# Six chunks' raw rows turned, and their gate logits made, inside the scan's last chunk

## The edit

The gate matrix gets its column means subtracted once at the start, by a matmul with a tile of 1/D and a VectorE subtraction. With it, (x - mean) @ gate is x @ centred gate, so raw rows of X can be turned and multiplied before their statistics exist; the row factor is multiplied onto the logits afterwards by VectorE (`scaled`), and the bias is added (`offset`). Turns and logits of chunks 0 to 4 and the turns of chunk 5 take the EARLY slots of the last chunk (`ROWS_AT`), with PE writing and ScalarE copying. The turns of chunk 6 stand ahead of the MLP's first step, the logits of 5 and 6 ahead of hT, and chunk 7 is turned and multiplied in two halves behind the MLP. The first choice now takes 28 tiles, the second 4. Chunk 7's normalized rows are made by ScalarE in the second `route` and stored there.

```diff
             V.memset(mhalf, -0.5)
+            if x_dram is not None:
+                V.memset(ones[:, :], 1.0 / D).then_inc(mean_set, 1)
+                dve.wait_ge(mean_ok, 1)
+                V.tensor_tensor(C["gate"][:, :, :], C["gate"][:, :, :],
+                                PS[:, 6, 0:EXPERTS].unsqueeze(1).to_broadcast([P, DK, EXPERTS]), ALU.subtract).then_inc(centred, 1)
...
-            if x_dram is not None:
+            if x_dram is None:
+                for a in range(CTT):
+                    last = nc.scalar.activation(xn[:, 0, a, :], X[:, TT - CTT + a, :], ACT.Identity,
+                                                scale=C["late"][:, 0, a:a + 1], bias=C["late"][:, 1, a:a + 1])
+                last.then_inc(xn_ok, 1)
+            else:
...
+            if x_dram is not None:
+                pe.wait_ge(mean_set, 1)
+                for k in range(DK):
+                    last = nc.tensor.matmul(PS[:, 6, 0:EXPERTS], ones[:, :], C["gate"][:, k, :], start=(k == 0), stop=(k == DK - 1))
+                last.then_inc(mean_ok, 1)
+                pe.wait_ge(centred, 1)
...
+        ROWS_AT = {
+            ("T", 0): (0, 0), ("T", 1): (0, 1), ("x", 0): (0, None), ("x", 1): (1, 0), ("c", 0): (1, 1), ("x", 2): (1, None),
+            ("c", 1): (2, 0), ("x", 3): (2, 1), ("c", 3): (2, None), ("c", 2): (3, 0), ("z", 0): (3, 1), ("xp", 0): (3, None),
+            ("dt", 0): (4, 0), ("dt", 1): (4, 1), ("z", 1): (4, None), ("z", 2): (5, 0), ("z", 3): (5, 1),
+        }
...
-        CHOSEN = [slice(0, 4 * CTT), slice(4 * CTT, TT)]
+        CHOSEN = [slice(0, 7 * CTT), slice(7 * CTT, TT)]
...
-                if EARLY[p][engine] == n and has_front:
-                    front(p, k + 1, 1 - par)
+                if EARLY[p][engine] == n:
+                    if has_front:
+                        front(p, k + 1, 1 - par)
+                    else:
+                        rows(p)
...
+            def rows_turned(c, d, into):
+                wait_read(pe, c, ("pj", 0), ("pj", 1))
+                for t in range(CTT):
+                    last = nc.tensor.transpose(into[:, t * P:(t + 1) * P], X[:, c * CTT + t, d * P:(d + 1) * P], C["ident"][:, :])
+                return last
+
+            def logits(c, into):
+                for t in range(CTT):
+                    for d in range(DK):
+                        last = M(into[:, t * EXPERTS:(t + 1) * EXPERTS], r_turned(c)[:, d, t * P:(t + 1) * P], C["gate"][:, d, :],
+                                 start=(d == 0), stop=(d == DK - 1))
+                return last
+
+            def rows(p):
+                if p not in ROWS_AT:
+                    return
+                c, d = ROWS_AT[p]
+                wait_free(p, MCH)
+                if d is None:
+                    wait_read(pe, MCH, *[q for q in ROWS_AT if ROWS_AT[q] in ((c, 0), (c, 1))])
+                    last = logits(c, bank(p, MCH))
+                else:
+                    last = rows_turned(c, d, bank(p, MCH))
+                last.then_inc(written(p, MCH), 1)
+
+            def between(p):
+                if p == ("g", 2):
+                    for d in range(DK):
+                        last = rows_turned(6, d, PS[:, R_T[6] + d, :])
+                    last.then_inc(r_T, 1)
+                elif p == ("hT", 0):
+                    wait_read(pe, MCH, ("z", 2), ("z", 3))
+                    logits(5, PS[:, R_L[5], :]).then_inc(r_l, 1)
+                    pe.wait_ge(r_xT, 1)
+                    logits(6, PS[:, R_L[6], :]).then_inc(r_l, 1)
...
-            def rows_turned(c):
-                pe.wait_ge(r_xn, c + 1)
-                if c >= 2:
-                    pe.wait_ge(r_xT, c - 1)
+            run(pe, turn, front, back, lambda: None, between)
+            for h in range(2):
+                wait_read(pe, MCH - 1, ("pj", h))
+                if h == 0:
+                    pe.wait_ge(r_l, 2)
                 for d in range(DK):
-                    for t in range(CTT):
-                        last = nc.tensor.transpose(PS[:, R_T[c % 2] + d, t * P:(t + 1) * P], r_rows(c, t)[:, d * P:(d + 1) * P], C["ident"][:, :])
+                    for t in range(2):
+                        last = nc.tensor.transpose(PS[:, R_T[7] + h, (2 * d + t) * P:(2 * d + t + 1) * P],
+                                                   X[:, 7 * CTT + 2 * h + t, d * P:(d + 1) * P], C["ident"][:, :])
                 last.then_inc(r_T, 1)
-
-            def logits(c):
-                pe.wait_ge(r_xT, c + 1)
-                if c >= 2:
-                    pe.wait_ge(r_lg_ok, c - 1)
-                for t in range(CTT):
+            for h in range(2):
+                pe.wait_ge(r_xT, h + 2)
+                for t in range(2):
                     for d in range(DK):
-                        last = M(PS[:, R_L[c % 2], t * EXPERTS:(t + 1) * EXPERTS], r_turned(c)[:, d, t * P:(t + 1) * P], C["gate"][:, d, :],
-                                 start=(d == 0), stop=(d == DK - 1))
-                last.then_inc(r_l, 1)
-
-            def between(p):
-                if p == ("hT", 0):
-                    rows_turned(0)
-                    rows_turned(1)
-                    logits(0)
-                    rows_turned(2)
-                    logits(1)
-                    logits(2)
-                elif p == ("fc", 0):
-                    rows_turned(3)
-                elif p == ("pj", 0):
-                    logits(3)
-
-            run(pe, turn, front, back, lambda: None, between)
-            rows_turned(4)
-            rows_turned(5)
-            logits(4)
-            rows_turned(6)
-            logits(5)
-            logits(6)
-            rows_turned(7)
-            logits(7)
+                        last = M(PS[:, R_L[7], (2 * h + t) * EXPERTS:(2 * h + t + 1) * EXPERTS],
+                                 xrT[:, h, (2 * d + t) * P:(2 * d + t + 1) * P], C["gate"][:, d, :], start=(d == 0), stop=(d == DK - 1))
+            last.then_inc(r_l, 1)
...
+            def rows(p):
+                if p not in ROWS_AT:
+                    return
+                c, d = ROWS_AT[p]
+                wait_written(act, p, MCH)
+                if d is None:
+                    act.wait_ge(yz_ok, 2 * (MCH - 1))
+                    F(r_lg[:, c * CTT:(c + 1) * CTT, :], bank(p, MCH)[:, 0:CTT * EXPERTS].rearrange("p (t e) -> p t e", e=EXPERTS),
+                      ACT.Copy).then_inc(read(p, MCH), 1)
+                else:
+                    F(r_turned(c)[:, d, :], bank(p, MCH), ACT.Copy).then_inc(read(p, MCH), 1)
...
-            run(act, turn, front, back, lambda: None)
-            for n, ts in enumerate(CHOSEN):
+            def exponentials(n):
                 act.wait_ge(r_shift, n + 1)
-                F(r_lg[:, ts, :], r_lg[:, ts, :], ACT.Exp).then_inc(r_exp, 1)
+                F(r_lg[:, CHOSEN[n], :], r_lg[:, CHOSEN[n], :], ACT.Exp).then_inc(r_exp, 1)
+
+            def between(p):
+                if p == ("fc", 0):
+                    exponentials(0)
+
+            run(act, turn, front, back, lambda: None, between)
+            for h in range(2):
+                act.wait_ge(r_T, h + 2)
+                F(xrT[:, h, :], PS[:, R_T[7] + h, :], ACT.Copy).then_inc(r_xT, 1)
+            exponentials(1)
...
-                G_.tensor_tensor(r_rstd[:, ts], r_rstd[:, ts], mhalf[:, :, :].rearrange("p a b -> p (a b)")[:, 0:ts.stop - ts.start],
+                G_.tensor_tensor(r_rstd[:, ts] if n < 2 else C["late"][:, 0, :], r_rstd[:, ts], mhalf[:, :, :].rearrange("p a b -> p (a b)")[:, 0:ts.stop - ts.start],
                                  ALU.pow).then_inc(r_pow, 1)
 
             def between(p):
                 if p == ("v", 0):
                     power(0)
-                elif p == ("xa", 1):
                     power(1)
...
             power(2)
+            gp.wait_ge(r_pow, 3)
+            G_.tensor_tensor(C["late"][:, 1, :], r_mean[:, GROUPS[2]], C["late"][:, 0, :], ALU.mult).then_inc(r_pow, 1)
...
             def normal_rows(c):
-                dve.wait_ge(r_pow, 1 if c < 4 else 2 if c < 7 else 3)
+                dve.wait_ge(r_pow, 1 if c < 4 else 2)
                 for a in range(CTT):
                     t = c * CTT + a
-                    last = V.tensor_scalar(r_rows(c, a), tile(c, a), r_mean[:, t:t + 1], r_rstd[:, t:t + 1], ALU.subtract, ALU.mult)
+                    last = V.tensor_scalar(r_rows(c, a), tile(c, a), r_mean[:, t:t + 1], r_rstd[:, t:t + 1], ALU.add, ALU.mult)
                 last.then_inc(r_xn, 1)
 
-            def turned(c):
-                dve.wait_ge(r_T, c + 1)
-                if c >= 2:
-                    dve.wait_ge(r_l, c - 1)
-                V.tensor_copy(r_turned(c), PS[:, R_T[c % 2]:R_T[c % 2] + DK, :]).then_inc(r_xT, 1)
-
-            def take_logits(c):
-                dve.wait_ge(r_l, c + 1)
-                V.tensor_tensor(r_lg[:, c * CTT:(c + 1) * CTT, :], PS[:, R_L[c % 2], 0:CTT * EXPERTS].rearrange("p (t e) -> p t e", e=EXPERTS),
```

(101 more changed lines are left out.)

## What the kernel has to compute

```python
def ffn(h):                                   # h = layernorm(x); 8 experts, top 2, capacity 640 per choice
    logits = h @ gate_w.T + gate_b
    topk_prob, topk_idx = top_k(softmax(logits), 2)
    ...                                       # rows gathered per expert, two matmuls with relu, weighted sum
def attn(h):                                  # h = layernorm(x)
    h = h + mamba(rmsnorm(h))                 # scan along time, 512 channels x 16 states
    h = h + square(relu(rmsnorm(h) @ c_fc_w.T)) @ c_proj_w.T
    return h
x = x + 0.5 * ffn(layernorm(x))
x = x + attn(layernorm(x))
x = x + 0.5 * ffn(layernorm(x))               # layernorm(x) = (x - mean) / sqrt(var + 1e-5)
```

## Where the time went without the edit

| | before |
|---|---|
| measured, median of 3 runs | 2034.54 us (2029.64 to 2038.21) |
| profiled execution: time, span | 2036.66 us, 2034.8 us |
| PE busy | 1683.6 us (83%) |
| DVE busy | 1650.2 us (81%) |
| ACT busy | 972.4 us (48%) |
| POOL busy | 1313.3 us (65%) |
| DVE scans, L1560, 448 + 64 | mean 1273 ns in the larger group |

### Profiler output for the unedited kernel

The page is one execution under the profiler, slowest core; times in us unless marked ns, Lnnn a source line. Parts: engine busy times, 40 slices in busy tenths (PEclk is TensorE's granted clock), DMA queues, the critical chain, the costliest instruction groups (busy, mean ns, idle before and its releaser), DMA issues. The chain is left out here.

```text
span 2034.8 us, 31072 instructions
## 1 busy us (share of the span) xinstructions
PE 1683.6 (83%) x10790; PEld 1390.1 (68%) x10792; DVE 1650.2 (81%) x2910; ACT 972.4 (48%) x1586; POOL 1313.3 (65%) x822
## 2 busy tenths in 40 slices
PE   5279999995777798989888898987586289999996
PEld 5179999995345556656565656555475189999996
DVE  5857767665499999999999999999983867767765
ACT  2423333331356676766766676675621423333321
POOL 1246656456387788888888888888830446555555
PEclk8589999997888898998999899997876589999998
DMA  6344344342544434454444444444420534343431
GB/s 210 105 100 102 89 85 95 75 80 33 183 136 145 147 131 157 135 157 137 156 140 151 138 152 143 159 128 156 140 70 31 184 81 101 85 85 85 90 70 24
DMA packets 161115, 237.58 MB, mean 117 GB/s; under 512 B 29498, under 2 KB 85424, under 8 KB 160432
## 3 DMA queue, kind: packets, MB, share of 16 engines
q1 hardware_dynamic: 130224, 198.84, 30.7%
q0 software_dynamic: 30720, 36.53, 11.0%
HBM read 202.57 MB, written 38.34 MB: 118 GB/s over the span
## 5 line engine op out<-in xcount | busy, mean ns | idle before, releaser
L1466 POOL TENSOR_TENSOR m_dB<-m_DTU,m_BC 128x1024 f32<-128x1024 f32 x256 | 603.3, 2362 | 152.4 <-DVE m_HS L1560 78.9
L1560 DVE TENSOR_TENSOR_SCAN PS<-PS,m_ST,m_dB 128x512 f32<-128x512 f32 x448 | 553.2, 1273 | 25.8 <-POOL m_dB L1466 25.1
L1239 ACT ACTIVATE PS<-m_DT,m_A 128x512 f32<-128x512 f32 x512 | 332.0, 681 | 205.4 <-DVE m_ST L1576 205.2
L1190 PEld LDWEIGHTS PS<-keep_ident,m_G 128*128 128x128 f32 x2048 | 255.5, 151 | 170.5 <-issue 74.5
L1190 PE MATMUL PS<-keep_ident,m_G 128*128 128x128 f32 x2048 | 295.6, 291 | 68.1 <-POOL m_G L1455 43.5
L1567 DVE TENSOR_TENSOR m_G<-PS,m_BC 128x512 f32<-128x512 f32 x448 | 298.1, 673 | 0.0
L612 PE MATMUL PS<-e_xh,e_wh 128*128 128x256 f32 x1008 | 290.8, 288 | 0.0
L669 ACT ACTIVATE e_hh<-e_u 128x512 fp32r<-128x512 f32 x252 | 156.4, 633 | 271.0 <-DVE e_u L725 267.9
L612 PE MATMUL PS<-e_xl,e_wh 128*128 128x256 f32 x1008 | 285.1, 283 | 0.0
L612 PE MATMUL PS<-e_xh,e_wl 128*128 128x256 f32 x1008 | 285.0, 283 | 0.0
L630 PE MATMUL PS<-e_wh,e_hh 128*128 128x256 f32 x1008 | 280.8, 279 | 0.0
(11 more groups left out here) (237 smaller groups left out, 3048.4 us busy)
## 6 DMA issues: line engine op xcount, KB each, us to landing
m_BC<-bc_rows SPq DMA_DIRECT2D x512, 256.0 KB, 3.8
layer_raw<-w SPq DMA_DIRECT2D x64, 512.0 KB, 3.8
keep_X<-x SPq DMA_DIRECT2D x4, 1024.0 KB, 9.3
xrows<-r_xn SPq DMA_DIRECT2D x8, 512.0 KB, 4.6
sums<-keep_X SPq DMA_DIRECT2D x4, 1024.0 KB, 11.2
out<-keep_X SPq DMA_DIRECT2D x4, 1024.0 KB, 11.5
keep_X<-sums SPq DMA_DIRECT2D x3, 1024.0 KB, 13.4
e_xin<-xrows,e_gix POOLq DMA_INDIRECT x160, 3.2
```

Source lines behind the costliest of these rows:

```text
L1190: last = M(PS[:, B_Y + j, ts], G[:, n % NG, j, ts], C["ident"][:, :], is_transpose=True, start=False, stop=(s == DS - 1 and a == CTT - 1))
L1239: return nc.scalar.activation(out, in_, func, **kw)
L1466: G_.tensor_tensor(dB[:, s % 2, :, :], DTU[:, es, :], BC[:, s % NBC, 0:1, :].to_broadcast([P, 2, CT]), ALU.mult).then_inc(dB_ok, 1)
L1560: V.tensor_tensor_scan(HS[:, :] if on_pool(n, j) else state(n, j), state(n, j), dB[:, s % 2, j, :], ST[:, s, e:e + 1], ALU.mult, ALU.add). ...
```

## Expected

VectorE was taken to limit the scan, with PE's queue delaying hT behind it. Savings of 7 us before the last join and 24 behind it, less 1 in the last chunk, made 30 us: 2005 us, range 1997 to 2014.

## Timing with the edit

Faster: a run takes 1.5% less time than it did.

| | before | after |
|---|---|---|
| measured, median of 4 runs | 2033.85 us (2029.64 to 2038.21) | 2006.74 us (1999.26 to 2017.58) |
| ratio after to before, 95% interval | | 0.9852 (0.9819 to 0.9885) |
| profiled execution: time, span | 2036.66, 2034.8 us | 1999.26, 1997.4 us |
| PE, DVE busy | 1683.6, 1650.2 us | 1666.9, 1641.7 us |
| ACT, POOL busy | 972.4, 1313.3 us | 981.8, 1312.9 us |

The kernel got 27.1 us faster (1.5%). The runs of one kernel scatter by up to 20 us, and the profiled execution of the changed kernel is the fastest of its four, so the two spans lie 37.4 us apart.

A forecast was written before the change was run, and what follows sets the result against it.

The forecast's parts named there:

- The tail behind the last join: Last join to the end of the choice: only chunk 7 left, 33.2 us down to 9.5, saving 24 us.
- 3.6 us of logits behind chunk 7's last copy: Behind the last join: two halves of chunk 7's logits on PE take 3.6 us of the 9.5 us left.
- PE's queue ahead of hT: Behind the scan: only logits of chunks 5 and 6 precede hT, which starts 6 us earlier; last join 1542.5 to 1535.5.
- the turn of chunk 3: In the MLP ahead of fc: this turn is gone, saving about 1 us.
- The last chunk of the scan: Turned rows and logits take over empty preparation slots, PE and ScalarE no fuller than in earlier chunks; charged 1 us.
- The feared stall of the ring of two PSUM banks: Last scan chunk: VectorE waits about 1.1 us in each of 32 steps for decays; end at 2040 us; slower 0.02.
- the first choice as gone from the tail: Behind the last join: only chunk 7 is left, with about 18 operations on 32 columns and an exponential, 4.2 us.
- What was called off the path: Chunk 7's store moves into the second routing, off its ScalarE and DMA path; centring falls into the first wait for x.

## Looking back

### Why the prediction was right

The prediction said 2005 us, 30 less than before; the kernel takes 2006.74 (4 runs each, 27.1 us less; 32.4 us in the traces by the stretches that the change touches, from the last chunk of the scan to the end of the choice). **The main cause is where the turns and gate logits of chunks 0 to 6 stand.** In the kernel before, chunks 4 to 6 stood between the last join of the MLP and the choice, and chunks 0 to 2 ahead of hT (the transposed rows that the MLP's first matmuls need) in PE's queue; most of that work now runs in slots of the scan's last chunk in which PE and ScalarE had nothing. With this work moved back behind the scan, and with it the first exponential and the split of the choice, but raw rows, the centred gate and chunk 7's short path kept, the kernel took 2034.16 us, 0.9975 of the kernel before (interval 0.994 to 1.001), and the touched stretches were 28.4 us longer than in the changed kernel, of 32.4 us in all.

**The tail behind the last join.** Predicted: from 33.2 to 9.5 us, 24 saved. Measured in the traces: to 7.4, 25.8 saved. With only chunks 4 to 6 put back behind the join, and the choice for their 12 tiles with them, it took 26.4 us, 19.0 of these 25.8 (2028.66 us in all). The other 6.8 us are left for chunk 7's own shorter path and the first choice, finished before the join; no variant separates the two. The prediction put 3.6 us of logits behind chunk 7's last copy. They took 1.95 us (16 matmuls), at a granted clock of 1.00 where the old tail's last logits took 3.58 at 0.50, and the first half of them ran beside that copy. They were not even the last thing waited for: the row factor from GpSimd came at 1534.6 us, 0.6 later. For these reasons the tail's saving was sized 2 us too small.

**PE's queue ahead of hT.** Predicted: hT about 1 us behind hr (the normalized rows that it is made of) instead of 7.5, and the scan's end to the last join 7 us shorter. Measured: hT 0.1 us behind hr, and 8.1 us shorter. With chunks 0 to 2 alone put back ahead of hT, hT came 8.6 us behind hr and this stretch was 7.9 us longer (2016.61 us in all), so the mechanism is shown. The two logits that stayed took 1.85 and 1.93 us instead of 3.6 and fit wholly into the wait for hr.

The 8.1 us are a sum with terms that the prediction left out, and part of the agreement is luck. The wait for PE gave 7.4 us. Another 2.4 us came from the MLP's first steps: from the end of the scan to the end of the second output projection it took 14.2 us before and 11.8 after, with the same instructions, at a granted clock of 0.51 and 1.00 in the first 6 us. The six traces fall into two groups here. The three kernels that turn chunk 6 on PE right ahead of the MLP took 11.8 us in each case, at 1.00; the three that do not took 14.2 to 14.7, at 0.50 to 0.51. In the last 2 us of the scan PE was busy for 1.6 us in the first group and for 0.7 in the second. No variant moved the turns of chunk 6 alone, so that they keep the clock up is the reading that fits all six traces, not one shown by itself. Against this, hr came 1.2 us later behind that projection, as GpSimd's power for the 12 tiles of chunks 4 to 6 (2.41 us) now stands ahead of chunk 7's factor; and from hT to the join it took 0.5 us more, though the turn of chunk 3, 1 us by the prediction, is gone from it.

**The last chunk of the scan.** Charged 1 us; it is 1.5 us longer (115.7 against 114.2), and VectorE stood idle in it for 3.5 us against 1.9. The feared stall of the ring of two PSUM banks, in which VectorE would wait 1.1 us in each of 32 steps, did not come: VectorE runs 24 scans in 40 us as before. The variants bear out a small price: 113.5 and 113.9 us with none or half of the chunks in the scan, 115.3, 115.7 and 116.6 with four to six. The last two have the same instructions in this stretch, so 1 us is scatter.

**A step that the prediction did not name: the exponential of the first choice.** It moved from behind the MLP's last copy to ahead of the first fc (the MLP's first matmuls). Moved back alone, it kept VectorE waiting 21.07 us, the tail was 10.7 us longer and the kernel took 2016.0 us. The prediction counted the first choice as gone from the tail without saying that this hangs on ScalarE's order. The three moves cost 7.9, 19.0 and 10.7 us one at a time in these stretches, 37.6 together, against 33.9 that the two stretches behind the scan won: they overlap in part.

**What was called off the path stayed off it.** The second routing takes 42.9 us against 42.8 with chunk 7's normalization and store in it, and the start up to the first scan 562.2 against 563.0 with the centring in it.

**What stays open** is the share of the raw rows by themselves: 4.0 us by one pair of traces, 5 us by the medians, with an interval from 12 us faster to 2 us slower than the kernel before. They are the condition, though: rows that need their statistics first could not be turned inside the scan in this order of work.

### What to carry to other kernels

Look for work that stands behind a serial stretch only because it needs a per-row statistic: a mean folded into the weights and a factor put in after the matmul let it run on raw data, in slots of an earlier stage that are empty in its last round. The gain came here from the place, not from the algebra, so check that the host stage has slots on every engine that the work needs. In an in-order queue, a short operation (here an exponential of 0.38 us) placed behind another engine's chain can cost more than 10 us. Where a sum comes out right, compare its terms as well: here a change of PE's clock that nobody had counted was worth 2.4 of 8.1 us in one of them.

### What the runs showed of the hardware

In the six traces, one of each kernel, the first scan starts at 562.2, 563.0, 571.6, 574.2, 574.2 and 575.1 us, with the same instructions ahead of it but for the centring. This part of the runs' scatter, up to 13 us, arises in the first 60 us. The changed kernel's first routing, in its profiled run, and the same lines in the kernel with the late exponential (PE alone, start, duration):

```profile
23.45 3.76 PE L421 MATMUL PS<-keep_gate,r_xnT 128*128 128x8 f32 x32
27.07 3.61 PE L413 MATMUL PS<-keep_ident,r_xn 128*128 128x128 f32 x16
30.49 3.73 PE L421 MATMUL PS<-keep_gate,r_xnT 128*128 128x8 f32 x32
```

```profile
23.48 6.83 PE L421 MATMUL PS<-keep_gate,r_xnT 128*128 128x8 f32 x32
30.17 3.65 PE L413 MATMUL PS<-keep_ident,r_xn 128*128 128x128 f32 x16
33.62 6.83 PE L421 MATMUL PS<-keep_gate,r_xnT 128*128 128x8 f32 x32
```

The busy times of the engines in the first 60 us of the second kernel (PE, PEld, DVE, ACT, POOL), then granted clock, DMA share and GB/s:

```profile
0.00:60.00 60.00, 40.98 (x194) 40.91 (x194) 26.14 (x100) 10.87 (x16) 10.06 (x24) 1.00 0.71 233
```

32 logits matmuls of 8 columns take 3.76 us or 6.83 us, the 16 turns 3.6 us in either case. Four such groups of logits make 12.3 us, and the first scan starts at 562.2 or 575.1 us. The changed kernel's record shows why: its granted clock reads 0.52 from 27 to 30 us, over turns, and 0.99 from 31 to 34 us, over logits. In the second trace it reads 1.00 over the whole of the first 60 us, over the slow matmuls too. Their 213 ns each are about what the same matmuls took in the old tail (3.58 us for 16, 224 ns) at a granted clock of 0.50, the 1.2 GHz level. The packed traces say where the 1.00 comes from: the second one has no clock entry at all before 127.6 us, and where there is none the view reads 1.00. The changed kernel's entries begin at 23.7 us. So the second run was at the lower level in its first 60 us, by the durations, and the view doesn't show it.

For the same reason the runs with the higher mean clock are, against sense, the longer ones: 0.923 to 0.924 with 2028 to 2031 us, 0.906 to 0.908 with 2010 to 2019 us for the kernel with three chunks ahead of hT. The Trainium skill, TensorE: Matmul & The Clock Gate, section "Seeing it yourself", warns that clock events in traces of this chip were observed to be unreliable and that a single one is not to be trusted fully. The traces here agree that a reading has to be checked against durations, with a 1.00 over matmuls of 213 ns; what misleads in them is the lack of entries, not an entry that is wrong.

The same matmuls show the clock's price inside a run. In the kernel with three chunks ahead of hT, logits of 16 matmuls took 1.95 us at a granted clock of 1.00 (1512 to 1520 us) and 3.42 to 3.56 us at 0.55 (1520 to 1530 us), although PE was busy for 9.80 of those 10 us. Eight turns took 1.23 us at 1520.2 us and 1.95 us at 1527.9.
